# Self stage of a gated cross- and self-attention block: split scores against plain fp32 scores in four row groups

## What was changed

The rows stage stores queries (scaled) and keys transposed in plain fp32, without high and low parts; the subtractions on VectorE that made the low parts are gone. The self stage holds four buffers of a pair of batches, with four heads on the 128 partitions, 32 rows each. The scores of four heads, one in each group of 32 rows, are issued in turn into four banks, after a product of two table rows per bank that writes the mask for its four heads. All mask tables are loaded at once. The copies of thirds are gone. The mix goes through the four column groups in turn. The output projection, the residual and the store go by tiles of 128 rows that reach across batches: 25 of them in place of 32. The loops over batches are written out.

```diff
 # rows stage
-                for n, scale in enumerate((-LOGIT_SCALE, 1.0)):        # ScalarE, high part
-                    act.activation(qk_hi[u % 2][n][:, :, half(t)], turned_qk[n][:], ACT.Copy, scale=scale).then_inc(qk_hi_done, 1)
-            def split_qk(t):                                            # VectorE, low part
-                    dve.scalar_tensor_tensor(qk_lo[u % 2][n][:, :, half(t)], turned_qk[n][:], scale,
-                                             qk_hi[u % 2][n][:, :, half(t)], ALU.mult, ALU.subtract).then_inc(qk_lo_done, 1)
+                    act.activation(qk_t[u % 2][n][:, :, half(t)], turned_qk[n][:], ACT.Copy, scale=scale).then_inc(qk_copied, 1)
...
-def load_stacks(engine, qk_parts, q_stack, k_stack, first, landed, whole=True):
-    for stack, at, places in ((q_stack, SIDE, ((0, 0, 2), (2, 0, 1))), (k_stack, 0, ((1, 2, 2), (0, 2, 1)))):
...
+def load_pair_of_batches(engine, qk_turned, begin, u):
+    buf = u % PAIR_BUFS
+    for n, (pair, at) in enumerate(((begin.q_pair[buf], SIDE), (begin.k_pair[buf], 0))):
+        src = qk_turned[n].rearrange("(k p) n -> p k n", p=P)
+        engine.dma_start(pair[:, :, at:at + 2 * S], src[:, :, u * 2 * S:(u + 1) * 2 * S]).then_inc(begin.pair_in[buf], 16)
+
+def load_tables(engine, table_dram, begin):
+    for j in range(HPT):
+        engine.dma_start(f32(begin.table_rows[j * HD:j * HD + 2, :, :]), table_dram.rearrange("b a n -> a b n")
+                         ).then_inc(begin.table_in, 16)
...
 # self stage
-            def copy_third(buf, before, n):                             # ScalarE; the same for keys on VectorE
-                act.activation(q_stack[buf][2 * HD:3 * HD, heads, SIDE:SIDE + 2 * S],
-                               f32(q_stack[buf][0:HD, heads, SIDE:SIDE + 2 * S]), ACT.Copy).then_inc(q_third, 1)
...
-                for k in range(KT):
-                    h = k * HPT + j
-                    last = pe.matmul(scores[0:QR, j, k * S:(k + 1) * S], q_stack[buf][:, h, odd * QR:(odd + 1) * QR],
-                                     k_stack[buf][:, h, odd * S:(odd + 1) * S], start=True, stop=True)
-                last.then_inc(scored, 1)
+                for j in banks:
+                    rows = slice(j * HD, j * HD + 2)
+                    pe.matmul(scores[0:QR, j, 0:KT * S], table_rows[rows, b, queries_at:queries_at + QR],
+                              repeated(table_rows[rows, b, 0:S].unsqueeze(1), 1, KT), start=True, stop=False)
+                for k in range(KT):
+                    for j in banks:
+                        rows = slice(j * HD, (j + 1) * HD)
+                        last = pe.matmul(scores[0:QR, j, k * S:(k + 1) * S], q[rows, k, odd * QR:(odd + 1) * QR],
+                                         k_rows[rows, k, odd * S:(odd + 1) * S], start=False, stop=k == KT - 1)
+                        if k == KT - 1:
+                            last.then_inc(scored, 1)
...
-            def mix(b, odd, n, at, deep):                               # called for n = 0 to 3
-                for k in range(KT):
-                    last = pe.matmul(out_bank[odd][n * HD:(n + 1) * HD, k * QR:(k + 1) * QR], values[at][:, cols],
-                                     pt[:, n * KT + k, :], start=True, stop=True)
+            def mix(b):
+                for k in range(KT):
+                    for n in range(HPT):
+                        last = pe.matmul(out_bank[b % 2][n * HD:(n + 1) * HD, k * QR:(k + 1) * QR],
+                                         values[b % DEEP][:, cols], pt[:, n * KT + k, :], start=True, stop=True)
...
-                    last = three_products(pe, out_bank[odd][0:S, :], ot_hi[:, k, :], ot_lo[:, k, :], w_hi[:, k, :],
-                                          w_lo[:, k, :], k == 0, k == KT - 1)
+                for t in range(row_tiles_after(b), row_tiles_after(b + 1)):
+                    at = t * P % TOKENS
+                    for k in range(half * KT // 2, (half + 1) * KT // 2):
+                        last = three_products(pe, out_bank[b % 2][:], ot_hi[:, k, at:at + P], ot_lo[:, k, at:at + P],
+                                              w_hi[:, k, :], w_lo[:, k, :], k == 0, k == KT - 1)
...
             for b in range(B):
                 more = b + 1 < B
+                if more:
+                    score(b + 1, (0, 1))
                 turn_probs(b, 0)
                 turn_probs(b, 1)
                 turn_probs(b, 2)
+                if more:
+                    score(b + 1, (2, 3))
+                if b:
+                    project(b - 1, 0)
                 turn_probs(b, 3)
+                if b:
+                    project(b - 1, 1)
...
+                mix(b)
```

More of the change, by code:

```diff
@@ L886 @@
 PAIRS = B // 2
-STACKS = 3
-RING = 2 * STACKS
+PAIR_BUFS = 4
 DEEP = 3
-TAIL = B // RING * RING - RING
-SCORE_ROWS = STACK + 2
 QUERIES_AT = S
 TW = QUERIES_AT + S + 2 * SIDE
[L897 to L903, removed]
+PAIR_LOADS = 2
 PLACED = 2
@@ L914, in __init__ @@
         m = Memory(nc, ctx, "p_")
[L915 to L921, removed]
+        self.q_pair = [m.sb(f"q_pair{i}", [P, KT, 2 * QR]) for i in range(PAIR_BUFS)]
+        self.k_pair = [m.sb(f"k_pair{i}", [P, KT, 2 * S]) for i in range(PAIR_BUFS)]
+        table_space = m.sb("table_space", [P, B * TW], F32R)
+        self.table_rows = table_space[:].rearrange("p (b n) -> p b n", b=B)
+        size = 3 * KT * 2 * P
+        self.parts = [f32(table_space[:, i * size:(i + 1) * size]).rearrange("p (a k n) -> p a k n", a=3, k=KT)
+                      for i in range(2)]
+        self.unit_column, self.gate = m.sb("unit_column", [P, 1]), m.sb("gate", [P, 1])
         self.ends, self.ends_all = m.sb("ends", [B, 2]), m.sb("ends_all", [B, 2])
@@ L933, in __init__ @@
         self.tables_ready, self.tables_stored = m.sem("tables_ready"), m.sem("tables_stored")
-        self.pair_in = [m.sem(f"pair_in{i}") for i in range(STACKS)]
+        self.pair_in = [m.sem(f"pair_in{i}") for i in range(PAIR_BUFS)]
+        self.table_in = m.sem("table_in")
         self.cleared, self.copies_done = m.sem("cleared"), m.sem("copies_done")
-def load_stacks(engine, qk_parts, q_stack, k_stack, first, landed, whole=True):
-    for stack, at, places in ((q_stack, SIDE, ((0, 0, 2), (2, 0, 1))), (k_stack, 0, ((1, 2, 2), (0, 2, 1)))):
[L940 to L943, removed]
@@ L946, in load_tables @@
[L946 to L954, removed]
@@ L1005, in stage_rows @@
         sim = [m.sb(f"sim{i}", [P, 1]) for i in range(2)]
-        qk_hi = [[m.sb(f"{name}_hi0", [P, KT, 2 * P], F32R)[:] for name in ("q", "k")],
-                 [raw3[:, n, :, :].bitcast(F32R) for n in range(2)]]
-        qk_lo = [[m.sb(f"{name}_lo{i}", [P, KT, 2 * P], F32R) for name in ("q", "k")] for i in range(2)]
+        qk_t = [[m.sb(f"{name}_t0", [P, KT, 2 * P])[:] for name in ("q", "k")], [raw3[:, n, :, :] for n in range(2)]]
         turned_x, mixed = m.ps("turned_x", [P, KT, P]), m.ps("mixed", [P, D])
@@ L1088, in store_qk, with load_qk @@
                 width = t % 2 * P + P
-                sp.wait_ge(qk_hi_done, 2 * t + 2)
-                sp.wait_ge(qk_lo_done, 2 * t + 2)
+                sp.wait_ge(qk_copied, 2 * t + 2)
                 for n in range(2):
[L1092 to L1095, removed]
+                    dst = qk_parts[n].rearrange("(k p) n -> p k n", p=P)
+                    sp.dma_start(dst[:, :, u * 2 * P:u * 2 * P + width], qk_t[u % 2][n][:, :, 0:width]
+                                 ).then_inc(qk_stored[u % 2], 16)
+            def load_qk(u):
+                last = ((u + 1) * 2 * S - 1) // (2 * P)
+                for i in range(2):
+                    if last + 1 - i > 0:
+                        sp.wait_ge(qk_stored[i], 32 * ((last + 2 - i) // 2))
+                load_pair_of_batches(sp, qk_parts, begin, u)
             def store_sim(t):
@@ L1175, in add_ffn_bias @@
                 pool.tensor_tensor(x1_biased[t % 2][:], x1[:], ffn_bias[:], ALU.add).then_inc(x1_added, 1)
[L1177 to L1181, removed]
+            for q_pair in begin.q_pair:
+                for at in (REG, 2 * QR - 1):
+                    pool.memset(q_pair[:, :, at:at + 1], 0.0).then_inc(begin.cleared, 1)
             pool.memset(begin.unit_column[:], 1.0).then_inc(begin.cleared, 1)
@@ L1196, in _ @@
                     pool.memset(begin.sim, 0.0).then_inc(begin.sim_clear, 1)
-            pool.wait_ge(begin.pair_in[0], 16 * 4)
-            pool.wait_ge(begin.cleared, 3)
-            copy_registers(pool, begin.q_stack, begin.unit_column, begin.copies_done)
+            pool.wait_ge(begin.cleared, 2 * PAIR_BUFS + 1)
+            for u in range(2):
+                copy_registers(pool, begin, u)
         @block.scalar
@@ L1569, in _, with row_tiles_after, token_pieces, stage_self @@
             pe.wait_ge(begin.ends_step, 6)
-def stage_self(nc, shared, begin, qk_parts, values_dram, x1_dram, table_dram, out):
+TOKENS = 5 * P
+def row_tiles_after(batches):
+    return batches * S // P
+def token_pieces(b):
```

(270 more changed lines are left out.)

208 lines of the change are left out of this document (62 added, 146 removed).

## What the kernel has to compute

```python
x = x + tanh(g_xattn[0]) * xattn(layernorm(x), ctx, ctx, ...)
xn = layernorm(x)
q, k, v = split(xn @ W_qkv)                     # 16 heads of 32
sim = mean over heads of cos(q[:, 5:], g_q);  sim = (sim - min) / (max - min)
pos = sim > 0.9                                 # a class for every token but the 5 registers
logits = (q * 32 ** -0.5) @ k.T
a_pos, a_neg = softmax over keys of class pos / not pos (registers are keys of both)
tokens take the result of their own class, registers the mean of both
x = x + tanh(g_ffn[0]) * (concat(out) @ W_proj + b_proj)
```

## Where the time went without the edit

| | |
|---|---|
| Median of three runs | 2549.43 us (2546.49 to 2551.34) |
| Profiled execution, its own time | 2558.12 us |
| Its span | 2556.3 us |
| TensorE products busy | 2458.9 us (96%) |
| VectorE busy | 1833.8 us (72%) |
| ScalarE busy | 1375.4 us (54%) |
| GpSimd busy | 509.9 us (20%) |
| Mean granted TensorE clock | 0.974 |

### One profiled run, no edit

How to read it: one execution, slowest core, us unless ns; L and a number is a source line. 1 busy time by engine, 2 the same in 40 slices (tenths; PEclk the granted TensorE clock), 3 DMA queues, 4 the chain that set the end, 5 groups by cost and what they waited for, 6 DMA issues and landing times. The chain is left out here.

```text
span 2556.3 us, 47641 instructions
## 1 busy us (share of the span) xinstructions
PE 2458.9 (96%) x17128; PEld 2210.8 (86%) x17128; DVE 1833.8 (72%) x3050; ACT 1375.4 (54%) x3052; POOL 509.9 (20%) x412
## 2 busy tenths in 40 slices
PE   7999999999999999999999999999968999979998
PEld 6889999999999999999999999999966878867787
DVE  7567777777777777777777777777757656657886
ACT  3355555555555555555555555555543434458996
POOL 0311111111111111111111111111114433324553
PEclk9999999999999999999999999999958999979999
DMA  7645554555554555554555554555548999988772
GB/s 222 207 120 132 130 136 112 131 128 131 127 136 114 129 130 128 134 130 116 127 132 129 130 129 121 128 130 129 125 110 165 226 227 212 172 194 177 179 174 68
DMA packets 310584, 369.16 MB, mean 144 GB/s; under 512 B 125398, under 2 KB 217974, under 8 KB 310390
## 3 DMA queue, kind: packets, MB, share of 16 engines
q1 hardware_dynamic: 308550, 365.01, 59.4%
q10 hardware_dynamic: 1840, 1.49, 0.2%
HBM read 151.83 MB, written 72.57 MB: 88 GB/s over the span
## 5 line engine op out<-in xcount | busy, mean ns | idle before, releaser
L740 DVE TENSOR_TENSOR c_parted<-c_prob,c_parted 128x600 fp32r<-128x600 f32 x512 | 400.7, 783 | 365.6 <-ACT c_prob L686 365.6
L864 PE MATMUL c_mix<-c_parted,c_v 120*66 120x200 f32 (+1 forms) x3072 | 549.4, 272 | 0.7 <-DVE c_parted L740 0.6
L849 PEld LDWEIGHTS c_pair<-c_q_stack,c_k_stack 100*120 100x120 f32 (+1 forms) x3072 | 522.2, 187 | 8.3 <-ACT c_prob L686 3.2
L849 PE MATMUL c_pair<-c_q_stack,c_k_stack 100*120 100x100 f32 (+1 forms) x3072 | 524.6, 228 | 3.6 <-DVE c_parted L740 2.1
L682 ACT ACTIVATE c_parted<-c_pair 128x600 fp32r<-128x600 f32 x512 | 344.5, 673 | 285.5 <-PE c_pair L849 285.1
L726 DVE TENSOR_REDUCE c_peak<-c_pair 100x1 f32<-100x724 f32 x512 | 457.0, 908 | 54.9 <-PE c_pair L811 39.5
L864 PEld LDWEIGHTS c_mix<-c_parted,c_v 120*66 120x66 f32 (+1 forms) x3072 | 421.3, 141 | 3.1 <-DVE c_parted L740 0.9
L664 ACT ACTIVATE c_v<-c_work 120x512 fp32r<-120x512 f32 (+1 forms) x192 | 115.6, 602 | 442.4 <-PE c_work L91 442.4
L686 ACT ACTIVATE c_prob<-c_pair 128x600 f32<-128x600 f32 x512 | 341.7, 667 | 0.0
L617 POOL TENSOR_TENSOR c_ct_lo<-e_stage,c_ct_hi 128x722 fp32r<-128x722 f32 x64 | 111.9, 1749 | 746.6 <-ACT c_ct_hi L650 746.6
L811 PE MATMUL c_pair<-c_k_stack,c_q_stack 96*100 96x362 f32 x1024 | 254.2, 329 | 0.0
(11 more groups left out here) (212 smaller groups left out, 5336.4 us busy)
## 6 DMA issues: line engine op xcount, KB each, us to landing
c_k_stack<-c_k_hi SPq DMA_DIRECT2D x1024, 90.2 KB, 2.1
e_stage<-in_ctx SPq DMA_DIRECT2D x32, 1444.0 KB, 6.4
c_k_stack<-c_k_lo SPq DMA_DIRECT2D x512, 90.2 KB, 2.1
c_q_stack<-q_parts SPq DMA_DIRECT2D x192, 100.0 KB, 2.4
mix_parts<-w_mixed SPq DMA_DIRECT2D x64, 200.0 KB, 3.2
p_q_stack<-qk_parts SPq DMA_DIRECT2D x11, 800.0 KB
p_k_stack<-qk_parts SPq DMA_DIRECT2D x11, 800.0 KB
r_x_rows<-in_x SPq DMA_DIRECT2D x25, 256.0 KB, 11.0
```

The source lines that it names most:

```text
L740: dve.tensor_tensor(p[:, :, 1, :], prob[i % 2][:], p[:, :, 0, :], ALU.subtract).then_inc(p_lo_done, 1)
L849: return pe.matmul(pair[i % 2][0:r, t // (CT // 2), col:col + S], k_stack[:, i, c_cols(t)], q_stack[:, i, :], start=True, stop=True)
L864: return pe.matmul(mix[g % 2][0:VW, at * 2 * S:(at + 1) * 2 * S], v[0:r, t, i, :], parted[i % PR][0:r, t, :, :].rearrange("p a s -> p (a s)"),
```

## Expected

TensorE was taken to bound the self stage: batches of 7.3 us in place of 8.33, about 1.0 us gained in some 31 batches, 31 us, plus a few at most on entry; forecast 2515 us, range 2485 to 2556.

## Measured

Change in run time: +1.6%.

The changed kernel is slower: 2591.6 us median (2587.36 to 2597.26, four runs) against 2550.39 us of the kernel before beside it, a ratio of 1.016 with a 95% interval of 1.0145 to 1.0175. The prediction, 2515 us in a range of 2485 to 2556, missed the sign.

The account below looks back on a forecast made before the run.

Parts of the forecast that it names:

- the 25 projections: Self stage, TensorE: projecting 25 tiles of 128 rows for 32 of 100 makes the projection 2.3 us on average, from 2.92.
- The scores: Self stage, TensorE, per batch: scores and mask about 1.0 us if products overlap fourfold, about 2.0 with half of that.
- The mix: Self stage, TensorE: the mix stays at 2.0 us a batch at most.
- TensorE with some waits: Self stage: likeliest batch 7.3 us, a gain of about 1.0 us in some 31 batches, 31 us.
- the forecast's 6.7 and 7.7: Self stage: TensorE's work in us a batch, with fourfold overlap of the scores or only half of that.
- ScalarE and VectorE: Self stage: each loses two copies a batch, of 0.87 and 0.57 us, leaving 5.8 and 6.1 us; neither limits.
- The other side named in the prediction: Self stage: row groups run one after another, scores 4.1 us, TensorE 9.8 us a batch, about 2595 us; slower had chance 0.15.
- Entering the self stage: Start of self stage: no more waiting for the last tile's two low-part subtractions, a gain of a few us at most.
- The rows stage: Stage before the self stage: stays limited by TensorE's products, which the change leaves.

## Looking back

### Why the prediction was wrong

The main cause of the slowdown is the granted TensorE clock behind batches without a projection. The change projects 25 tiles of 128 rows in 32 batches, so one batch in four or five has no projection (a thin batch). Such a batch ran in 6.2 us at full clock (one of the six in 6.6), with 12 products fewer and 1.2 us of waits on TensorE; then the clock fell from 2.4 to 1.2 GHz, and the next batch took 15.0 us on average in place of 8.5. Six such pairs lost 4.7 us each against two batches before, 28 us of the 41. The next largest parts are four other batches with falls of their own (about 10 us) and a longer entry into the stage (about 7 us); smaller differences both ways make up the rest. With unread filler products in the thin batches the kernel took 2561.2 us, and with the projection put back to 100 rows a batch 2562.2 us, against 2591.6 us as changed and 2550 to 2552 us before. The kernel before, with the projection of every sixth batch cut to one product, took 6 us more, with the clock at half during part of the batch behind each. Whether it is the missing products or the waits of a thin batch that bring the clock down was not separated: the filler took away the extra waits too. And what sets off the falls in other batches stays open.

Point by point:

- The prediction spread the 25 projections over 32 batches, 2.3 us each on average in place of 2.9, and priced all of TensorE's work at full clock. This is the step that failed. A projection is done whole or not at all, so the saving came as 2.3 us in one batch (8.53 to 6.2) and was paid back as 6.5 us in the next (15.0 in place of 8.5). The steady stretch read from the trace before showed a clock of 1.00 where every batch had the same work; it says nothing about a batch that has less. Of the 77 us between forecast and measurement, six times 6.5 us, 39 us, are this step (an estimate from the batches of one trace).
- The scores were to cost about 1.0 us with masks if four row groups overlapped, 2.0 if half of that was had. They cost 2.2 us. The overlap itself is there: the first batch issues all four groups at once, at half clock, and 32 records take 1.63 us, while 16 records of two groups take 1.65 us. But in the steady loop the diff issues the scores for two banks at a time, so four row groups never ran side by side there: the forecast of 1.0 us could not be had, and 2.0 was nearly right. The Trainium skill, on the page "TensorE: Matmul & The Clock Gate" (section "Part 3: Packing small matmuls — row/col tiling"), has products in distinct row groups run concurrently; the 1.63 and 1.65 us agree.
- The mix was put at 2.0 us "at most", and took 0.87. Going through the four column groups in turn was in the diff and was worth 1.2 us a batch.
- A batch was to take 7.3 us on average, "TensorE with some waits". This failed too, and apart from the clock. At full clock a batch with a projection took 8.53 us (7.84 of TensorE work, 0.69 of waiting) and one without 6.2 (5.0 and 1.2); for 25 and 7 of them the mean is 8.0, an estimate from these rows. So even without falls behind the thin batches the gain would have been about 0.3 us a batch, some 9 us, and not 31. The mean TensorE work, 7.2 us, lies between the forecast's 6.7 and 7.7, but by luck: the mix was 1.1 us cheaper than forecast and the scores 1.2 dearer than with full overlap. The waits, 0.8 us a batch on average, had no price of their own. Taking the wait of 0.69 us away by issuing the scores earlier left 8.53 us, since a wait of 0.65 us came up in front of the projection. A full batch was not shorter than before, and only the thin ones could have gained.
- ScalarE and VectorE were to lose their copies, with 5.8 and 6.1 us of work left in a batch, and not to limit. The work came out so: 5.0 to 5.8 and 6.0 to 6.1 us in a full batch. But the 0.69 us that TensorE waits in it are for a copy of VectorE's, so an engine with work to spare still held TensorE up.
- The other side named in the prediction, row groups one after another at 9.8 us a batch and 2595 us, came out at nearly the measured time for a reason that the traces refute: the scores took 2.2 us and not 4.1. A rival that has the right number is still to be held against the rows.
- Entering the self stage was to gain a few us at most, as the last tile has no low parts to make. It lost about 7: the first scores waited 17.0 us for the tables, which are now loaded all at once.
- The rows stage was said to be untouched in time, and nearly was: 12.8 us a tile, against 12.9 in one execution with the old stage and 13.1 in another, which had a single wait of 4.24 us in it.

### What to carry to other kernels

When a change moves work of TensorE out of some steps of a loop whose clock is full, look at each step, and not at the mean: a step that is short of work can cost more in the next one than it saved. Work spread evenly (here 100 rows in every batch) was 29 us better than less work in lumps. And in a profile with the same engine busy at 90% and more, read the granted clock by step, cut at an event of the loop, before explaining a slow step by its waits.

### What was not expected of the hardware

Adding 72 products of 512 columns, whose results nobody reads, made the kernel 30 us faster (2561.2 against 2591.6 us). The clock fell although no wait of TensorE in the six thin batches, or in the mixes right behind them, was longer than 1.09 us, and stayed at half through most of a batch in which TensorE was busy for 14.2 of 15.4 us. Plain fp32 products of 32 output rows ran in 0.87 us instead of 2.04 for the same 32 records when their order went through the four column groups rather than staying in one.
